# Experts' weights repeated over the partitions by DMA instead of by products

### What is the reference?

```python
x = x + attn_a(layernorm(x))          # causal, 16 heads of 64
x = x + ffn(layernorm(x))
x = x + attn_b(layernorm(x))          # not causal; it also adds its own input
x = x + ffn(layernorm(x))

def ffn(x):                            # x: 2 x 256 tokens x 128 on one core
    shared = silu(x @ Sg) * (x @ Su) @ Sd
    probs = softmax(x @ Wr)            # 16 experts
    topk_p, topk_i = top_k(probs, 2)
    cw = zeros(T, 16).at[token, topk_i].add(topk_p)
    for each expert e:                 # every expert on every token
        acc += (silu(x @ Wg[e]) * (x @ Wu[e]) @ Wd[e]) * cw[:, e]
    return acc + shared
```

### Which lines change?

The weights' split in two parts (`cw_split`) becomes one subtraction (`cw_keep`), and the transpose gives 16 rows, one for each expert. ScalarE copies them to `cw_rows`; a DMA stores the 16 KB in HBM, and four DMAs of 256 KB read them back, each one row of 4 KB that is written to 64 partitions. The steps `spread` are gone, and all 32 steps `weigh` are on GpSimd (`weigh_pool`), with `cw_wide` in SBUF as the operand. So that a group of four blocks is one run of memory, block b pairs expert b with expert b + 8, and the weights' columns are ordered on the host to match. `qk_full` and `xt_full` now lie in buffers that are used at other times, there are 27 filling steps at the start instead of 31, and the lists of all engines are made anew; of those the diff shows TensorE's from the last layer's experts on, and GpSimd's.

```diff
     "pe": """
...
-        logits:2=2 gate_up:19=5 gate_up:23=4 turn:61=0 gate_up:18=2 turn:63=6 turn:62=3 turn:56=0 gate_up:20=7
-        av:30=1 av:29=6 av:31=0 av:28=3 cw_t:2=5 gate_up:21=2 out:24=0 out:30 out:25 out:31 out:27 spread:21=1
-        spread:19=3 spread:20=5 spread:23=6 out:28 out:26 spread:22=7 out:29 gate_up:24=2 gate_up:22=5 gate_up:26=1
-        gate_up:25=3 down:21=4 spread:26=0 x_t:7=5 down:18 spread:25=2 spread:24=6 down:19 logits:3=5 gate_up:27=6
-        gate_up:28=1 gate_up:30=7 down:20 gate_up:29=3 down:24 down:22 gate_up:32=5 gate_up:31=2 cw_t:3=0 down:25
-        gate_up:33=1 down:26 spread:29=6 spread:31=3 down:23 spread:30=7 spread:28=0 spread:33=2 down:27=1
-        gate_up:35=7 down:30 spread:35=0 gate_up:34=4 spread:32=6 spread:34=5 down:31 down:33 down:29 down:32 down:28
-        down:34 down:35""",
...
+        turn:59=2 x_t:6=0 turn:61=1 turn:63=6 turn:62=5 logits:2=4 out:24=0 out:25 out:26 av:31=3 av:30=6 av:29=5
+        av:28=1 out:31 out:30 out:27 out:29 out:28 cw_t:2=2 gate_up:20=7 gate_up:18=4 gate_up:19=6 gate_up:21=3
+        x_t:7=5 gate_up:23=1 gate_up:26=0 logits:3=2 gate_up:22=6 gate_up:25=5 gate_up:32=4 gate_up:27=3 gate_up:30=2
+        cw_t:3=1 gate_up:24=7 down:18=6 down:23 gate_up:28=1 down:19 down:21 down:20 gate_up:35=7 gate_up:34=0
+        gate_up:29=5 down:27=1 down:22 gate_up:31=2 down:25 down:26 down:30 gate_up:33=3 down:24 down:29 down:28
+        down:34 down:32 down:33 down:31 down:35""",
...
+        pow:2 scale:20 scale:23 scale:25 scale:27 scale:26 scale:29 scale:28 scale:31 scale:30 scale:24 weigh_pool:3
+        weigh_pool:4 weigh_pool:5 weigh_pool:8 weigh_pool:1 weigh_pool:2 pow:3 weigh_pool:6 weigh_pool:7 pow:4
+        residual:4 b_low:2.0 b_low:2.1 scale:33 weigh_pool:13 weigh_pool:11 scale:35 weigh_pool:15 scale:34
+        weigh_pool:10 weigh_pool:12 weigh_pool:17 weigh_pool:16 weigh_pool:14 scale:37 scale:36 scale:32 scale:41
+        pow:5 scale:39 scale:38 scale:40 scale:42 scale:43 scale:46 residual:5 scale:44 scale:45 scale:49 scale:47
+        scale:50 scale:51 scale:48 scale:53 scale:55 scale:57 scale:52 scale:54 scale:56 scale:58 scale:59 scale:60
+        scale:61 pow:6 scale:62 scale:63 pow:7 weigh_pool:21 weigh_pool:20 weigh_pool:19 weigh_pool:23 weigh_pool:24
+        weigh_pool:22 weigh_pool:26 weigh_pool:25 weigh_pool:30 weigh_pool:29 weigh_pool:28 weigh_pool:32
+        weigh_pool:34 weigh_pool:31 weigh_pool:33 weigh_pool:35""",
...
-        cw_parts = sb("cw_parts", [P, 2, TILES, P // EXPERTS, EXPERTS], F32R)
-        cw_s = sb("cw_s", [P, 2, SEQ], F32R)
+
+
+        cw_rows = sb("cw_rows", [EXPERTS, 2, SEQ])
+        cw_wide = sb("cw_wide", [P, 2, FPAIRS, SEQ])
+
+        qk_full = cw_wide[:, 1, 0:2 * QK, :].rearrange("p (r a) n -> p r a n", a=2)
+        cw_kept = nc.dram_tensor("cw_kept", (UNITS, 2, FPAIRS * SEQ), F32, kind="Internal").ap()
...
+        def weigh_on(eng, k):
+
+            u, block = k // FBLOCKS, k % FBLOCKS - 1
+            eng.wait_ge(cw_loaded[u][block // 4], 2 * 16)
+            eng.wait_ge(gated, COUNT["hidden", k])
+            place = hid[:, k % HID, :]
+            return eng.tensor_tensor(place, cw_wide[:, u % 2, block, :], place, ALU.mult)
...
+            for u in sorted(range(UNITS), key=lambda u: COUNT["take_cw", u]):
+                eng.wait_ge(cw_taken, COUNT["take_cw", u])
+                eng.dma_start(cw_kept[u].rearrange("g (a t) -> (g a) t", t=SEQ), cw_rows[:, u % 2, :]).then_inc(cw_stored[u], 16)
+                eng.wait_ge(cw_stored[u], 16)
+                if u >= 2:
+                    for k in range((u - 2) * FBLOCKS + 1, (u - 1) * FBLOCKS):
+                        weighed_ready(eng, k)
+                for part in range(2):
+                    for g in range(2):
+                        row = cw_kept[u, g, part * 4 * SEQ:(part + 1) * 4 * SEQ]
+                        wide = cw_wide[g * DH:(g + 1) * DH, u % 2, part * 4:(part + 1) * 4, :].rearrange("p a t -> p (a t)")
+                        eng.dma_start(wide, row.unsqueeze(0).to_broadcast([DH, 4 * SEQ])).then_inc(cw_loaded[u][part], 16)
...
+            def weigh(k):
+                weigh_on(eng, k).then_inc(weighed_pool, 1)
...
             def take_cw(u):
                 eng.wait_ge(cw_turned, COUNT["cw_t", u])
-                eng.activation(cw_s[:, u % 2, :], bank_of("cw_t", u)[:, 0:SEQ], ACT.Copy).then_inc(cw_taken, 1)
+                if u >= 2:
+                    eng.wait_ge(cw_stored[u - 2], 16)
+                eng.activation(cw_rows[:, u % 2, :], bank_of("cw_t", u)[0:EXPERTS, 0:SEQ], ACT.Copy).then_inc(cw_taken, 1)
...
-                eng.wait_ge(cw_done, COUNT["cw_split", (u, 2)])
+                eng.wait_ge(cw_done, COUNT["cw_keep", u])
                 for t in range(TILES):
-                    last = eng.transpose(bank_of("cw_t", u)[:, t * P:(t + 1) * P],
-                                         cw_parts[:, u % 2, t, :, :].bitcast(F32).rearrange("p a e -> p (a e)"), ident[:, :])
+                    last = eng.transpose(bank_of("cw_t", u)[0:EXPERTS, t * P:(t + 1) * P], prob_r[:, u % 2, 3, t, :],
+                                         ident[:, :])
...
-            def spread(k):
-
-                u, f = k // FBLOCKS, k % FBLOCKS
-                wait_bank(eng, "spread", k)
-                eng.wait_ge(cw_taken, COUNT["take_cw", u])
-                eng.wait_ge(consts, ALL_CONSTS)
-                eng.matmul(bank_of("spread", k)[:, 0:SEQ], select[:, f - 1, :], cw_s[:, u % 2, :], start=True, stop=True)\
-                   .then_inc(spread_made, 1)
-
             def down(k):
                 u, f = k // FBLOCKS, k % FBLOCKS
                 if f:
-                    eng.wait_ge(weighed, COUNT["weigh", k])
+                    weighed_ready(eng, k)
...
-            def cw_split(step):
-
-                u, part = step
-                kept = prob_r[:, u % 2, 3, :, :]
-                high, low = (cw_parts[:, u % 2, :, i, :] for i in range(2))
-                if part == 0:
-                    settle()
-                    link(eng.tensor_tensor(kept, prob_w[:, u % 2, :, 0:EXPERTS], rest_w[:, u % 2, :, 0:EXPERTS], ALU.subtract))
-                elif part == 1:
-                    settle()
-                    if u:
-                        eng.wait_ge(cw_turned, COUNT["cw_t", u - 1])
-                    link(eng.tensor_tensor(high, prob_w[:, u % 2, :, 0:EXPERTS], rest_w[:, u % 2, :, 0:EXPERTS], ALU.subtract))
-                else:
-                    settle()
-                    eng.tensor_tensor(low, kept, high.bitcast(F32), ALU.subtract).then_inc(cw_done, 1)
+            def cw_keep(u):
+
+                settle()
+                if u >= 2:
+                    eng.wait_ge(cw_turned, COUNT["cw_t", u - 2])
+                eng.tensor_tensor(prob_r[:, u % 2, 3, :, :], prob_w[:, u % 2, :, 0:EXPERTS], rest_w[:, u % 2, :, 0:EXPERTS],
+                                  ALU.subtract).then_inc(cw_done, 1)
...
             def weigh(k):
-                eng.wait_ge(spread_made, COUNT["spread", k])
-                eng.wait_ge(gated, COUNT["hidden", k])
-                place = hid[:, k % HID, :]
-                eng.tensor_tensor(place, bank_of("spread", k)[:, 0:SEQ], place, ALU.mult).then_inc(weighed, 1)
+                weigh_on(eng, k).then_inc(weighed, 1)
...
+    order = [e for pair in range(FPAIRS) for e in (pair, pair + FPAIRS)]
+
     def gates(shared, experts):
-        wide = experts.transpose(1, 0, 2).reshape(P, EXPERTS * DH)
+        wide = experts[order].transpose(1, 0, 2).reshape(P, EXPERTS * DH)
         return _np.concatenate([shared, wide], axis=1)
 
-    down = _np.concatenate([sd, wd.reshape(FPAIRS, P, P).transpose(1, 0, 2).reshape(P, FPAIRS * P)], axis=1)
+    down = _np.concatenate([sd, wd[order].reshape(FPAIRS, P, P).transpose(1, 0, 2).reshape(P, FPAIRS * P)], axis=1)
```

More of the change, by code:

```diff
@@ L42 @@
     "pe": """
[L43 to L62, removed]
@@ L125 @@
-    "pool": """
-        const:0 const:1 pow:0 scale:0 pow:1 scale:3 scale:2 scale:1 scale:7 scale:5 scale:6 scale:4 scale:8 scale:11
-        scale:10 scale:9 scale:13 scale:12 scale:14 scale:15 const:2 scale:17 scale:16 scale:18 scale:19 scale:22
-        scale:23 const:3 b_low:2.0 pow:2 scale:20 scale:25 scale:21 scale:24 scale:28 scale:31 scale:27 scale:30
-        scale:26 scale:29 b_low:2.1 pow:3 pow:4 scale:33 scale:32 scale:35 scale:37 scale:34 pow:5 scale:36 scale:38
-        scale:39 scale:40 scale:43 scale:44 scale:42 scale:41 scale:45 residual:4 scale:49 scale:47 scale:46 scale:48
-        scale:50 scale:55 scale:52 scale:51 scale:54 scale:53 residual:5 scale:59 pow:6 scale:58 scale:57 scale:60
-        scale:61 scale:62 scale:63 scale:56 pow:7""",
+        fill:27 x_t:0=0 qk:0=1 qk:1=2 qk:2=3 qk:3=4 scores:0=5,6 scores:2=7,1 scores:1=0,3 scores:3=2,4 v:0=5 v:1=1
@@ new lines @@
+        qk:4=0 v:3=6 v:2=4 turn:0=1 x_t:1=3 qk:6=5 qk:7=7 qk:5=1 turn:2=0 turn:1=2 turn:5=6 turn:7=4 scores:4=0,5
```

(101 more changed lines are left out.)

65 lines of the change are left out of this document (6 added, 59 removed).

### Where does the old version spend its time?

The page is one execution under the profiler, slowest core; times in us unless marked ns, Lnnn a source line. Parts: engine busy times, 40 slices in busy tenths (PEclk is TensorE's granted clock), DMA queues, the critical chain, the costliest instruction groups (busy, mean ns, idle before and its releaser), DMA issues.

```text
span 192.2 us, 5041 instructions; the slowest of 8 cores (190.8 to 192.2 us)
## 1 busy us (share of the span) xinstructions
PE 186.2 (97%) x1637; PEld 166.2 (86%) x1637; DVE 151.4 (79%) x536; ACT 132.3 (69%) x424; POOL 81.1 (42%) x122
## 2 busy tenths in 40 slices
PE   6999999999999989999999999999999999999994
PEld 6888897897968988999999988788799697999994
DVE  0369878879998795789999898897499889478681
ACT  3289999999987934024799867799986672853320
POOL 5104776688971862110028265737912780010000
PEclk9999999999999999999999999999999999999999
DMA  5903094370000000000000000000000000000010
GB/s 142 209 31 107 18 334 105 131 232 6 0 2 3 0 0 5 0 3 0 0 3 2 5 0 0 3 0 0 3 2 3 2 0 3 0 3 0 2 30 28
DMA packets 2617, 6.82 MB, mean 35 GB/s; under 512 B 416, under 2 KB 928, under 8 KB 2464
## 3 DMA queue, kind: packets, MB, share of 16 engines
q1 hardware_dynamic: 2160, 5.71, 10.2%
q10 hardware_dynamic: 432, 0.79, 1.6%
HBM read 6.23 MB, written 0.26 MB: 34 GB/s over the span
## 4 chain that ended last, share of the span: by engine, by line
PE 79%; issue 9%; DVE 5%; POOL 3%; ACT 1%; POOLq 0%; DVEq 0%
PE bank L682 13%; PE bank L721 12%; PE bank L694 11%; PE bank L708 10%; PE bank L613 9%; PE bank L615 8%; PE bank L614 8%; PE bank L610 4%; POOL probs L483 3%; PE bank L659 2%; PE bank L773 2%; DVE probs_t L888 1%; PE bank L635 1%; DVE xn L845 1%; ACT probs L555 1%
## 5 line engine op out<-in xcount | busy, mean ns | idle before, releaser
L483 POOL TENSOR_TENSOR probs<-probs,rec 128x512 f32<-128x512 f32 x32 | 32.5, 1040 | 31.2 <-DVE rec L881 31.1
L488 POOL TENSOR_TENSOR probs<-probs,rec 128x128 f32<-128x128 f32 x64 | 33.4, 551 | 26.0 <-DVE rec L881 25.9
L888 DVE COPY probs_t<-bank 128x384 f32<-128x384 f32 (+1 forms) x64 | 38.3, 615 | 5.4 <-PE bank L694 5.3
L555 ACT ACTIVATE probs<-bank,negmax 128x256 f32<-128x256 f32 x64 | 29.7, 485 | 5.9 <-DVE negmax L866 5.2
L694 PE MATMUL bank<-ident,probs 128*128 128x128 f32 x224 | 32.2, 276 | 0.5 <-DVE probs_t L888 0.5
L555 ACT ACTIVATE probs<-probs,negmax 128x128 f32<-128x128 f32 x64 | 28.4, 453 | 1.4 <-DVE negmax L874 1.4
L694 PEld LDWEIGHTS bank<-ident,probs 128*128 128x128 f32 x224 | 25.2, 141 | 4.5 <-issue 1.7
L708 PE MATMUL bank<-probs_t,values 128*64 128x256 f32 (+1 forms) x256 | 26.6, 357 | 0.1
L595 ACT ACTIVATE silu_s<-bank 128x256 f32<-128x256 f32 x31 | 11.4, 384 | 20.1 <-DVE raw_e L977 11.3
L708 PEld LDWEIGHTS bank<-probs_t,values 128*64 128x64 f32 x256 | 16.8, 137 | 8.2 <-issue 1.2
L866 DVE TENSOR_REDUCE negmax<-bank 128x2 f32<-128x512 f32 x32 | 20.8, 679 | 2.5 <-PE bank L682 2.5
(11 more groups left out here) (109 smaller groups left out, 446.7 us busy)
## 6 DMA issues: line engine op xcount, KB each, us to landing
raw_w<-in_attn_b SPq DMA_DIRECT2D x3, 512.0 KB, 5.3
raw_e<-in_experts SPq DMA_DIRECT2D x1, 1152.0 KB, 6.3
raw_w<-in_attn_a ACTq DMA_DIRECT2D x3, 256.0 KB, 6.6
raw_w<-in_attn_a SPq DMA_DIRECT2D x3, 256.0 KB, 8.0
raw_e<-in_experts SPq DMA_DIRECT2D x1, 576.0 KB, 5.5
raw_o<-in_attn_a SPq DMA_DIRECT2D x1, 512.0 KB, 4.2
raw_o<-in_attn_b SPq DMA_DIRECT2D x1, 512.0 KB, 6.3
x<-in_x SPq DMA_DIRECT2D x2, 128.0 KB, 6.3
```

What stands on the lines that cost most here:

```text
L483: last = eng.tensor_tensor(probs[:, h % PROBS, :, :], probs[:, h % PROBS, :, :], rec[:, h % PROBS, :].unsqueeze(2).to_broadcast([P, TILES, ...
L488: last = eng.tensor_tensor(part, part, rec[:, h % PROBS, t:t + 1].to_broadcast([P, (t + 1) * P]), ALU.mult)
L555: last = eng.activation(probs[:, h % PROBS, t, 0:keys], scored, ACT.Exp, scale=-1.0 if causal else 1.0, bias=negmax[:, h % PROBS, t:t + 1] ...
L888: eng.tensor_copy(probs_t[:, h % TURNS, 0:cols], bank_of("turn", h)[:, 0:cols]).then_inc(turn_taken, 1)
```

### How long did it take before?

| | before |
|---|---|
| time, median of 3 runs | 193.99 us (193.96 to 195.75) |
| profiled execution, its own time | 194.0 us |
| its span in the profile (slowest core) | 192.2 us |
| spans of the eight cores | 190.8 to 192.2 us |
| TensorE products busy | 186.2 us, 97% |
| VectorE busy | 151.4 us, 79% |
| ScalarE busy | 132.3 us, 69% |
| GpSimd busy | 81.1 us, 42% |
| data moved by DMA | 6.82 MB |

### Faster or slower?

Slower: a run takes 11.0% more time than it did.

The changed kernel takes 215.95 us (median of 4, 215.43 to 216.39) and the kernel before 194.87 us (median of 4, 193.96 to 213.71): a ratio of 1.110 with a 95% interval of 1.096 to 1.124. It is 11% slower. The 213.71 us is, by its time, an execution of the kernel before at the lower clock that all four of the changed kernel had on some cores, and it isn't in the ratio. The profiled execution of the changed kernel took 215.65 us.

The account below looks back on a forecast made before the run. TensorE was taken as the bound: 194.0 us less 3.8 us of spreading products gives 190.2 us, and about 1.5 us of idling at the end gives back part; predicted 191.7 us, range 189.2 to 195.0.

Parts of the forecast that it names:

- The 3.8 us of spreading products: On TensorE: removing 32 spreading products, at 0.12 us each, saves 3.8 us, nearly all of it on the path.
- After the last turning TensorE has 9.0 us, and idles 1.5 to 3.5 us for the weights.: At the end: 9.0 us of TensorE steps against 10.5 to 12.5 us for weights, weighings and a down; idle about 1.5, at most 3.5 us.
- The 2 us hoped for: In the last weights' load: four transfers take perhaps 2 us less than 6.3 us, since they read only 16 KB.
- The strongest rival named then: At the end: transfers queue, the last sixteen weighings start late, TensorE stalls some 7 us, giving 197 us; no separate chance given.
- GpSimd has room, 654 ns for a weighing.: On GpSimd: eight weighings cost 5.2 us; with 2.04 us of work from 73 to 100 us, there is room.
- Earlier units have attention to fill the wait.: Before the last unit: attention work fills TensorE's wait for the weights; no size of its own given.

### Why was the prediction wrong?

The prediction was 191.7 us, between 189.2 and 195.0, with 0.16 for slower by over 1%. The kernel took 215.95 us against 194.87 us.

**Main cause: the clock.** The prediction took 3.8 us of products off 194.0 us at the durations of the kernel before. That presupposes its TensorE clock, 1.0 throughout, and this step failed. The remade order of the start no longer has the six filling products (of the identity, with unused results) between the second and the third step of q and k. TensorE then runs sixteen full-precision products and the scores in one piece from 7.9 us on, the granted clock falls to 0.81 between 12 and 13 us and stays there until about 171 us. Taking ten filling products (six there, four earlier) out of the kernel before, and changing nothing else, gave 212.92 us against 195.34 us. Putting only those six into the changed kernel gave 201.35 us, with none of 32 cores at the lower clock, where the changed kernel had 26 of 32. Beside the kernel before on the same chip, the changed kernel lost 19.4 us in its repetition (215.00 against 195.58 us) and 7.2 us with the six products (201.35 against 194.12 us, on another chip). So some 12 us hang on six products of 0.8 us in all, and neither on the DMA path nor on the spreading products. The profiles say the same core by core: on 28 cores of eight profiled executions the sixteen products ran in one piece in 3.72 us, and all 28 fell to 0.81; on the 36 others they were broken by other work or a wait, or ran at a clock of 0.50, and none fell. The prediction said nothing of the start, where the diff has orders made anew and fewer fillings.

**The 3.8 us of spreading products.** They did go: the profile has 1595 products in place of 1637, 32 of the 42 being the spreading ones. The credit was somewhat too large. With the fillings of the kernel before, the full clock and the exponential moved (see the table switch below), TensorE's products are busy 183.0 us by the median of the eight cores, against 185.4 us before, 2.4 us less. In the same profiles its waits grew from 3.2 to 8.8 us by the median, and the difference of the two is about the 3 us that the median core took more (194.9 against 191.9 us). The prediction had counted new waits only at the end.

**"After the last turning TensorE has 9.0 us, and idles 1.5 to 3.5 us for the weights."** The sum was mis-sized: a down step is four products in the profile, not two (144 for the 36 blocks), so eighteen cost about 8 us and not 4, and TensorE had some 13 us of work to cover the 10.5 to 12.5 us that the prediction gave the way of the weights. By its own sum there was then no wait left, so it is luck that the cost came out near the forecast: without the late transfers the kernel took 1.9 us less. Of the way itself the loads were issued 1.4 us after the store, where 2.6 us had been taken, each landed after 5.5 us by the median, and the four issues took 2.3 us in a row. The 2 us hoped for because they "read only 16 KB" came at best in part: 5.5 us is 0.8 us less than the 6.3 us of the large load. HBM was read for 10.43 MB in place of 6.23 MB, 4.2 MB more, which is all of the sixteen times 256 KB, so a row repeated to 64 partitions is read 64 times. The strongest rival named then, transfers that queue and a stall of 7 us at the end, did not happen.

**"GpSimd has room, 654 ns for a weighing."** One takes 732 ns, 12% more. The greater error is that only the sum of busy time was looked at. The weighings stand in one list with the scaling of the probabilities and wait there for the DMA, 19.1 us in all; what stands behind them waits too, and TensorE then waits for it (1.5 us in one place of one profile).

**"Earlier units have attention to fill the wait."** Only partly. From 30 to 160 us TensorE's waits rose from 1.0 to 5.3 us on the slowest core of a profile at full clock.

**What wasn't looked for at all: a table switch.** The new order of ScalarE puts the router's exponential between two Gelus of the last attention, which makes two table loads of 1.28 us on the path to the last output products. TensorE idles 2.5 us on every core, and on some cores its clock is then 0.50 for about 3 us (on one, from about 170 to 173 us). Moving the exponential ahead of those Gelus, with four fillings more at the start, took 3.1 us off the time, 201.35 to 198.27 us, and 1.6 us off the median span of a core. The Trainium skill, TensorE: Matmul & The Clock Gate, section HAM oscillation — how this bites in real kernels, describes this second price of a gap, a slow clock behind it, and the trace agrees where it came, with 0.21 us for products that take 0.12 us at full clock.

What stays open: the remaining 2.0% (198.27 against 194.12 us) is read from waits and not split by runs between the DMA's way, GpSimd's slower weighings and the new orders. Why unbroken products at the start bring the clock down is open too. No run put a plain pause in place of the six identity products; one core of the kernel without its fillings had chance waits of 1.11 us after the fourth of the sixteen products and 0.95 us after the last and kept its clock, and another had only a wait of 0.86 us after the last and lost it. The Trainium skill, TensorE: Matmul & The Clock Gate, section Seeing it yourself, calls that limit driven by current and so dependent on the data; no run here shows it, as none changed the data of the products.

### What carries over to other kernels?

On eight busy cores the order of the first dense products can decide the time, as it did here: when a list is remade, look at the granted clock of every core before and after, and don't drop what breaks up the first dense run without timing it, even if it looks like waste. When a change removes work and the kernel slows, compare products per microsecond in windows where TensorE never idles; if that has fallen for the same kind of work, look at the clock before you look for a wait. Work that waits for a DMA should not be put into an in-order list ahead of work that the bottleneck engine needs, and two functions of different tables shouldn't alternate on ScalarE just before the output products.

### What did the runs show of the hardware?

- The lower clock of 0.81 came to pairs of cores. In all executions the slowed cores are 0 with 1, 2 with 3, 4 with 5 or 6 with 7, never one of a pair alone; in one, cores 0, 1, 6 and 7 had 0.856 to 0.858 and the four between them 0.99 to 1.0. The Trainium skill, TensorE: Matmul & The Clock Gate, section Seeing it yourself, says that the limit takes the whole die (four cores); here the measurement differs, and it decides.
- It is decided early and lasts. In the profile of the changed kernel it fell at 12 to 13 us and returned at about 171 us, after 158 us with TensorE busy throughout. Two kernels with six products between the sixteen had none of 64 cores slowed. It isn't certain: the kernel before, which has the six as well, had a slowed pair in three of seven executions on one chip and in none of seven on each of two others.
- With 0.81 from 13 to 171 us a core takes 8% more for the whole kernel (212.3 against 196.1 us, medians of the cores of the same four executions).
- A transfer that repeats one row of 4 KB over 64 partitions is counted with 256 KB of HBM reads, and landed 3.8 to 7.3 us after its issue, 5.5 us by the median.
